# Stage boundaries rearranged in a recurrent-attention and mixture-of-experts layer, and the inverse norms of two projection jobs taken in one stretch on ScalarE

**Profile.** The page is one execution under the profiler, slowest core; times in us unless marked ns, Lnnn a source line. Parts: engine busy times, 40 slices in busy tenths (PEclk is TensorE's granted clock), DMA queues, the critical chain, the costliest instruction groups (busy, mean ns, idle before and its releaser), DMA issues.

```text
span 4625.9 us, 66240 instructions; the slowest of 8 cores (4603.5 to 4625.9 us)
## 1 busy us (share of the span) xinstructions
PE 4179.6 (90%) x19200; PEld 1613.3 (35%) x19200; DVE 2873.6 (62%) x3866; ACT 2634.8 (57%) x3064; POOL 635.7 (14%) x780
## 2 busy tenths in 40 slices
PE   5888888899996999999979888888999989999998
PEld 2322222233332444444433222223333334444443
DVE  5455554677874676767653555546677656666666
ACT  3688888888881222222226888888888711212121
POOL 3323222100000111111112222221000000000110
PEclk8999999999998999999989999999999999999999
DMA  6255741001115465545440000010001243646453
GB/s 144 40 64 72 84 52 46 15 14 42 59 61 166 142 177 169 174 167 177 147 119 8 5 10 5 6 37 1 14 28 37 80 152 132 194 134 196 135 189 120
DMA packets 106689, 418.30 MB, mean 90 GB/s; under 512 B 15792, under 2 KB 15792, under 8 KB 96304
## 3 DMA queue, kind: packets, MB, share of 16 engines
q0 software_dynamic: 62176, 287.68, 23.8%
q1 hardware_dynamic: 44176, 126.38, 8.9%
HBM read 418.04 MB, written 72.88 MB: 106 GB/s over the span
## 4 chain that ended last, share of the span: by engine, by line
PE 71%; DVE 12%; issue 7%; ACT 5%; DMA 4%; DVEq 0%; SPq 0%; ACTq 0%; POOL 0%; POOLq 0%
PE ps L891 18%; PE ps L789 17%; PE ps L774 9%; PE ps L922 9%; PE ps L769 5%; DVE r L1296 3%; ACT r L1035 3%; PE ps L713 3%; PE ps L897 2%; PE ps L906 2%; PE ps L937 2%; DVE r L1292 2%; DVE r L1291 2%; DMA r<-wfb 2%; PE ps L701 2%
## 5 line engine op out<-in xcount | busy, mean ns | idle before, releaser
L1035 ACT ACTIVATE r<-ps 128x1024 bf16<-128x1024 f32 x2048 | 1981.1, 1023 | 287.7 <-PE ps L789 176.7
L789 PE MATMUL ps<-r 128*128 128x512 bf16 x4096 | 1188.6, 382 | 78.0 <-DVE r L1296 77.2
L891 PE MATMUL ps<-r 128*128 128x512 bf16 x4096 | 938.7, 383 | 64.5 <-DVE r L1475 34.9
L774 PE MATMUL ps<-r 128*128 128x512 bf16 x2048 | 607.4, 378 | 23.1 <-ACT r L1035 20.1
L1069 ACT ACTIVATE r<-ps 128x512 f32<-128x512 f32 x256 | 152.9, 597 | 820.2 <-PE ps L897 816.1
L891 PEld LDWEIGHTS ps<-r 128*128 128x128 bf16 x4096 | 401.2, 99 | 554.4 <-issue 87.2
L789 PEld LDWEIGHTS ps<-r 128*128 128x128 bf16 x4096 | 360.2, 98 | 528.9 <-issue 223.1
L769 PE MATMUL ps<-r 64*128 64x512 bf16 x2048 | 401.3, 387 | 108.3 <-ACT r L1035 107.4
L922 PE MATMUL ps<-r 128*128 128x512 bf16 x2048 | 484.6, 380 | 0.8 <-DVE r L1446 0.8
L645 POOL DMA_DIRECT2D r<-wfb x256 | 135.2, 529 | 2531.6 <-PE ps L906 1553.7
L1303 DVE RECIPROCAL r<-r 128x512 f32<-128x512 f32 x128 | 428.1, 3345 | 0.7 <-DVE r L1348 0.4
(11 more groups left out here) (135 smaller groups left out, 3808.6 us busy)
## 6 DMA issues: line engine op xcount, KB each, us to landing
r<-wfb POOLq DMA_DIRECT2D x256, 608.0 KB, 4.6
r<-w2b POOLq DMA_DIRECT2D x64, 1024.0 KB, 7.1
r<-x SPq DMA_DIRECT2D x96, 512.0 KB, 6.1
wfb<-wf POOLq DMA_DIRECT2D x32, 608.0 KB, 7.7
ssp<-r SPq DMA_DIRECT2D x32, 512.0 KB, 3.0
r<-ssp SPq DMA_DIRECT2D x32, 512.0 KB, 6.7
out<-r SPq DMA_DIRECT2D x32, 512.0 KB, 4.2
w2b<-w POOLq DMA_DIRECT2D x8, 1024.0 KB, 15.4
```

Of the source, the lines that this page charges most:

```text
L774: mm = e.matmul(pair(r)[:, 512 * h:512 * (h + 1)], kp[u % 2][h][:, 128 * c:128 * (c + 1)], qp[u % 2][h], start=True, stop=True)
L789: mm = e.matmul(acc[h], v[:, c, 64 * h:64 * h + 128], att[t % 4][:, 512 * h:512 * (h + 1)], start=(c == 0), stop=(c == NT - 1))
L891: e.matmul(pair(r)[:, 512 * br:512 * (br + 1)], w[:, D * br + 128 * c:D * br + 128 * (c + 1)], nx[n][:, :, c, :], start=(c == 0), stop=False)
L1035: e.activation(att[t % 4], pair(r), AF.Exp).then_inc(pair_free[r[0]], 2)
```

**Starting point.**

| what | value |
|---|---|
| median of 3 runs | 4627.66 us |
| runs | 4620.91, 4627.66, 4783.05 us |
| profiled execution, its own time | 4627.5 us |
| span of the slowest core (6) in it | 4625.9 us |
| PE (TensorE matmul) busy | 4179.6 us, 90% |
| DVE (VectorE) busy | 2873.6 us, 62% |
| ACT (ScalarE) busy | 2634.8 us, 57% |
| POOL (GpSimd) busy | 635.7 us, 14% |
| mean granted TensorE clock, core 6 | 0.978 of full speed |
| chain that ended last | PE 71%, DVE 12%, issue 7%, ACT 5%, DMA 4% |

**Task.**

```python
xn = layernorm(x)                                  # [16, 2048, 1024]
# recurrent attention, 16 heads of 64 columns
h = layernorm(xn) * ln_w + ln_b
q, k, v = (h @ Wq + bq), (h @ Wk + bk), (h @ Wv + bv)
q, k = q / norm(q), k / norm(k)                    # per head
state = q
for _ in range(2):                                 # two steps
    state = softmax(state @ k.T) @ v               # per head
s = xn + state @ Wo + bo
# feed-forward part: 8 experts, 2 of them per token, as low-rank changes of one base
t = xn * rsqrt(mean(xn * xn) + eps) * norm_w
weights = top2(softmax(t @ gate_w.T))
act_e = silu(t @ w1.T + 2 * (t @ a1_e.T) @ b1_e.T) * (t @ w3.T + 2 * (t @ a3_e.T) @ b3_e.T)
g = silu(sum_e weights_e * (act_e @ w2.T + 2 * (act_e @ a2_e.T) @ b2_e.T))
out = x + s * g
```

**Patch.** Inverse norms. Before, each job's logarithm and exponential (128x512 each) were taken when its sum of squares was there, at key tiles 6 and 10 of a unit. Now the jobs 7+2u and 8+2u are taken together at key tile 10, by one logarithm and one exponential over 128x1024. The matrix passes of the unit's second job, one at each of tiles 6 to 13, are now 1, 3, 3 and 1 at tiles 8, 11, 12 and 13, those of tiles 11 and 12 ahead of the scores.

End of a unit. VectorE first copies both accumulators whole to SBUF and then frees them; what followed in PSUM (denominators moved across partitions, bias times denominator added) is now done in SBUF.

Step 1 to feed-forward part. The last 8 halves of the residual are loaded early into buffers of their own (`tx`), and their sums ahead of the end; the first low-rank product (`low_rank_in(0)`) and `select(0)` move up between the last halves; the first weights of the feed-forward part wait for the last spreading of the values instead of the last values product.

Entry of the first sequence. Tile buffers are doubled, weight loads come later, values products trail by four tiles, and the early jobs follow the transposes. Entry of the second sequence: Wv is laid out by halves, the first 8 values products use the first half alone, and the jobs begin at the ninth.

```diff
 def job_passes(step, u, c):
-    j = 8 + 2 * u + (c >= 6)
-    if step == 1 or j >= NJ:
-        return None
-    if c < 2:
-        return j, range(4 * c, 4 * c + 4)
-    if 6 <= c < 14:
-        return j, range(c - 6, c - 5)
-    return None
+    j = 8 + 2 * u + (c >= 8)
+    passes = {0: range(0, 4), 1: range(4, 8), 8: range(0, 1), 11: range(1, 4), 12: range(4, 7), 13: range(7, 8)}
+    return (j, passes[c]) if step == 0 and c in passes and j < NJ else None
+
+def inverses(step, u):
+    return [j for j in (7 + 2 * u, 8 + 2 * u) if step == 0 and j < NJ]
...
+def ready_at(u):
+    ns = [u - NPAIR] if u >= NPAIR else []
+    if u >= 26:
+        ns.append(u - 2)
+    if u in (27, 29):
+        ns.append(30 + (u - 27) // 2)
+    return ns
+LATE = 24
+
 def early_jobs(b, i):
     if b == 0:
-        if i == NT:
-            return [6, 7]
-        if i >= 4 and i % 4 < 2:
-            return [2 * (i // 4) - 2 + i % 4]
-        return []
-    if i == 0:
+        return {NT - 4: [0, 1], NT - 3: [2], NT - 2: [3], NT - 1: [4], NT: [5, 6, 7]}.get(i, [])
+    if i == 8:
         return [0, 1]
-    return [i // 2 + 1] if i % 2 == 0 and i <= 12 else []
+    return [i - 7] if 8 < i <= 14 else []
+
+def value_parts(b, i):
+    return [(i, 0), (i, 1)] if b == 0 else [(2 * (i % 8), i // 8), (2 * (i % 8) + 1, i // 8)]
...
+                if u == 25:
+                    e.wait_ge(d_mm, 2 * NT * b + 16)
+                    for n in range(LATE, NU):
+                        i, cols = n // 2, slice(512 * (n % 2), 512 * (n % 2 + 1))
+                        e.dma_start(out=tx[n - LATE], in_=x_h[b, 128 * i:128 * (i + 1), cols]).then_inc(tx_ld, 16)
...
-                e.wait_ge(x_ld[1], 16)
+                e.wait_ge(x_ld[0], 16)
+                e.wait_ge(c_rows, 48)
                 for h in range(2):
                     e.dma_start(out=wv[:, half * h:half * (h + 1)], in_=wv_h[:, half * h:half * (h + 1)]
-                                ).then_inc(wv_ld, 16)
+                                ).then_inc(wv_ld[h], 16)
...
                 for h in range(2):
                     e.wait_ge(o_mm, NFQ * b - KG * (1 - h))
                     e.dma_start(out=wv[:, half * h:half * (h + 1)], in_=wvb[:, half * h:half * (h + 1)]
-                                ).then_inc(wv_ld, 16)
-                    if h == 0:
-                        e.wait_ge(h_act, 2 * NFQ * b)
-                        slices_in(0)
-                        slices_in(1)
+                                ).then_inc(wv_ld[h], 16)
+                e.wait_ge(h_act, 2 * NFQ * b)
+                slices_in(0)
+                slices_in(1)
...
             e.wait_ge(w_cv, 16 * 41)
-            e.wait_ge(av_mm, NX * (b + 1))
+            e.wait_ge(v_rdy, (NPAIR + NU) * (b + 1))
...
+                first = j is not None and c in (11, 12)
+                if first:
+                    project(*j)
                 if t + 2 < NX:
                     sims(t + 2)
...
-            for d in range(NU - NPAIR - 1, NU):
+            for d in range(LATE - 1, NU):
                 out_claim(d)
                 out_project(d, range(ND))
+                if d == LATE - 1:
+                    low_rank_in(0)
...
-                q = sums_at(step, u, c - 3)
-                if q is not None:
-                    inverse(q)
+                js = inverses(step, u)
+                if js and c == 10:
+                    freed(e, sums_place(b, js[-1]))
+                    e.activation(rqs(js), rqs(js), AF.Ln).then_inc(j_ln, len(js))
+                if js and c == 10:
+                    e.wait_ge(j_ln, NJ * b + js[-1] + 1)
+                    e.activation(rqs(js), rqs(js), AF.Exp, scale=-0.5).then_inc(j_rs, len(js))
...
             def sums_out(step, u):
                 e.wait_ge(av_mm, NT * (g + 1))
                 e.wait_ge(a_fin, g)
-                e.tensor_copy(dens[0:64, :], acc[0][64:128, :])
-                e.tensor_copy(dens[64:128, :], acc[1][0:64, :]).then_inc(a_den, 1)
-                e.wait_ge(a_den, g + 1)
-                for h in range(2):
-                    rows = slice(64 * h, 64 * h + 64)
-                    mm = e.scalar_tensor_tensor(avs[rows, :], dens[rows, :], bqk[rows, 16 + p:17 + p],
-                                                acc[h][rows, :], op0=ALU.mult, op1=ALU.add)
-                mm.then_inc(a_av, 1)
+                e.tensor_copy(avs, acc[0])
+                e.tensor_copy(second, acc[1]).then_inc(a_av, 1)
+                e.wait_ge(a_av, g + 1)
+                e.tensor_copy(dens[0:64, :], avs[64:128, :]).then_inc(a_den, 1)
+                e.tensor_copy(dens[64:128, :], second[0:64, :]).then_inc(a_den, 1)
+                e.wait_ge(a_den, 3 * g + 1)
+                e.tensor_copy(avs[64:128, :], second[64:128, :]).then_inc(a_den, 1)
 
             def divided(step, u):
+                e.wait_ge(a_den, 3 * g + 3)
+                e.scalar_tensor_tensor(avs, dens, bqk[:, 16 + p:17 + p], avs, op0=ALU.mult, op1=ALU.add
+                                       ).then_inc(a_sum, 1)
                 e.reciprocal(rden, dens).then_inc(a_rec, 1)
...
             sums_out(1, NU - 1)
+            out_half(LATE - 1)
             divided(1, NU - 1)
-            for n in range(NU - NPAIR - 1, NU):
-                if n >= NU - NPAIR:
-                    out_ready(n)
+            select(0)
+            for n in range(LATE, NU):
                 out_half(n)
```

More of the change, by code:

```diff
@@ L117, in rotation_order @@
                 if i >= 1:
[L118 to L121, removed]
+                    use_at(5, "G", b, i - 1)
+                if 4 <= i < NT:
+                    use("V", b, i - 4)
             elif i < NT:
+                for j in early_jobs(b, i):
+                    use("J", b, j)
+                use("V", b, i)
+        for i in range(NT - 4, NT):
+            if b == 0:
                 for j in early_jobs(b, i):
@@ L252, in build_program, with x2_of, nx_buf, nxs_of @@
     nxs = r5(28672, D, BF16)
+    x2d, nxd, nsd = (r4(2048 * n, D, BF16) for n in range(3))
+    def x2_of(b, i):
+        return x2d if b == 0 and i % 2 else x2b
+    def nx_buf(b, i):
+        return nxd if b == 0 and i % 2 else nxb
+    def nxs_of(b, i):
+        return nsd if b == 0 and i % 2 else nxs
     mk = r5(12800, 128, F32)
@@ L267, in build_program @@
     rden = r4(20480, 512, F32)
+    second = rden
     raw = [r4(22528 + 2048 * n, 512, F32) for n in range(2)]
     sqb = [r4(26624 + 1024 * n, 512, BF16) for n in range(2)]
-    rq = [r4(28672 + 2048 * n, 512, F32) for n in range(2)]
+    rqb = r4(28672, 1024, F32)
+    rq = [rqb[:, 512 * n:512 * (n + 1)] for n in range(2)]
     nrm = [r4(32768 + 1024 * n, 512, BF16) for n in range(NQ)]
@@ L284, in build_program @@
     bobc = r0(28672, D, F32)
+    tx = [r1(4096 * n, 512, F32) for n in range(NU - LATE)]
     nx = [r2(8192 * n, 4 * D, BF16).rearrange("p (i c t) -> p i c t", i=4, c=ND) for n in range(2)]
@@ L314, in sem @@
         return nc.alloc_semaphore(name)
-    pair_free = [sem(f"pair_free{n}") for n in range(5)]
+    pair_free = [sem(f"pair_free{n}") for n in range(6)]
     def freed(e, r):
@@ L352, in build_program @@
     t_mm = sem("t_mm")
-    nx_st = [sem(f"nx_st{b}") for b in range(NB)]
+    nx_st = [[sem("nx_st0"), sem("nx_st1")], [sem("nx_st2")]]
     v_mm = sem("v_mm")
@@ L425, in tile_stored, with late_stored, half_of, tokens_stored @@
     def tile_stored(e, b, i):
-        e.wait_ge(s_st[i % 3], 16 * (dx_before[i % 3] * b + i // 3 + 1))
+        e.wait_ge(s_st[i % 3], 16 * (4 * b + i // 3 + 1))
+    def late_stored(e, b):
+        e.wait_ge(tx_st, 16 * (NU - LATE) * (b + 1))
+    def half_of(n):
+        return tx[n - LATE] if n >= LATE else dx[n // 2 % 3][:, 512 * (n % 2):512 * (n % 2 + 1)]
+    def tokens_stored(e, b):
+        for st in nx_st[b]:
+            e.wait_ge(st, 16 * NT // len(nx_st[b]))
     def job(j):
@@ L440, in sp_program @@
                     e.dma_start(out=xt[0][i % 7], in_=x_h[0, 128 * i:128 * (i + 1), :]).then_inc(x_ld[i % 7], 16)
-                    if i == 1:
+                    if i == 0:
                         for n, dst in enumerate((lnwbc, lnbbc, nwbc)):
                             e.dma_start(out=dst, in_=rows_h[n, :].partition_broadcast(128)).then_inc(c_rows, 16)
+                    if i == 2:
                         e.dma_start(out=bqk, in_=bqk_h).then_inc(c_bqk, 16)
[L445 to L450, removed]
+                    if i >= 7:
+                        tokens_out(i - 7)
+                for i in range(NT - 7, NT):
+                    tokens_out(i)
             e.wait_ge(g_v, 13 * (b + 1) + NT * (b + 1))
@@ L475, in sp_program @@
                 e.dma_start(out=dx[i], in_=x_h[b, 128 * i:128 * (i + 1), :]).then_inc(dx_ld[i], 16)
-            e.wait_ge(nx_st[b], 16 * NT)
-            for u in range(NU + NPAIR + 2):
+            tokens_stored(e, b)
+            for u in range(NU + 1):
                 if b + 1 < NB and u % 2 == 0 and u < NU:
@@ L494, in sp_program @@
```

(125 more changed lines are left out.)

108 lines of the change are left out of this document (54 added, 54 removed).

**Predicted.** It took TensorE and ScalarE, both nearly full, to stop each other in step 0, and TensorE to stand still at stage boundaries. Terms 50 + 15 + 25 + 15 + 15 + 20 = 140 us; 4628 - 140 = 4488 us, between 4430 and 4560.

**Outcome.** The edit saved 3.5% of the run time.

The changed kernel takes 4462.31 us (median), the kernel before on the same chip 4624.6 us: ratio 0.9648, 95% interval 0.9627 to 0.967. Single runs took 4457.86, 4460.96 and 4463.66 us against 4620.91, 4621.54 and 4627.66 us. Runs in which one die was over 1% longer at a lower clock count in the medians but in no ratio or list of runs, and for the kernel with both unit parts undone the stage lengths are those of cores 0 to 3, since the other die was 0.6% longer in its traced run. The forecast of 4488 us (4430 to 4560) holds the time.

A forecast was written before the change was run, and what follows sets the result against it.

The forecast's parts named there:

- the boundaries: Stage boundaries, where TensorE stands still: 25 and 15 us at step 1's ends, 15 us second entry, perhaps 20 us first.
- step 0's units with jobs: Step 0: 0.9 us of 2.1 us of TensorE waits per unit to go, 28 units x 2 sequences, 50 us.
- the units without jobs: Units without jobs, some 13 per sequence: about 0.6 us gained each at their start, 15 us.
- step 1's rest: Step 1 once output projections run: bound by TensorE's own work, so no gain.
- The first, residual tiles reloaded: Ends of step 1: residual tiles were reloaded; loading early, together with early weights, takes back 25 us and 15 us.
- The second reason, weights coming late: Ends of step 1: weights came late; loading early, together with residual tiles, takes back 25 us and 15 us.
- the 15.3 us load: Second entry: the chain stands 15.3 us in a load; values products on half of Wv hide it, 15 us.
- The first entry's 20 us: First 50 us: fewer loads ahead of first tiles and double buffers give perhaps 20 us, partly paid back by later jobs.
- The strongest counter-case: Single 2 us ScalarE stretch stops TensorE 1 us more than saved per unit, late jobs eat entry's gain: about 4629 us.

**Why the prediction was right, and where its terms were off.**

The time lay inside the range and 26 us below the point forecast (4488 against 4462 us). The main cause of the measured outcome is two things: the stage boundaries, and the earlier release of the accumulators at the end of each attention unit. With everything inside the units put back as it was, the kernel still took 4533 to 4541 us in three of its four runs, some 86 us less than the 4621 to 4628 us before: that is the boundaries. The other 76 us come from the units, and putting the old reading of the accumulators back alone cost 50.7 us of them (4513.0 against 4462.3 us). Putting the inverse norms apart again, one of the two parts that the change is named for, cost nothing (4458.8 us; ratio 0.9636, interval 0.9614 to 0.9658, against 0.9648): the boundaries and the early release alone reach the whole gain.

That the sum came so near is in part luck. By the stage lengths one term was 21 us too large (step 0's units with jobs), and three were too small by 63 us together (the units without jobs, step 1's rest, the boundaries).

**Boundaries: right in kind, under-sized.** Forecast 75 us in all; measured by stages 47.3 us at the two ends of step 1, 16.1 us at the second entry, 32.8 us at the first, 96 us, of which the feed-forward parts and the end gave 5 us back.

At the ends of step 1 the forecast named two reasons. The first, residual tiles reloaded, agrees with the traces: VectorE waited 25.8 and 14.1 us there for these loads before and not at all after, and the two ends gained 30.3 and 17.0 us. The early loads were not undone by themselves, nor were the low-rank product and the selection that moved up. The second reason, weights coming late, does not stand: before, the waits view shows TensorE on no load of weights there, and with the first weights again waiting for the last values product the stretch stayed at 26.4 and 27.4 us. After the change TensorE reaches the weights behind 15.7 us of output products, and then still waited 4.2 us in the waits view for the next ones.

At the second entry the forecast was that values products on half of Wv hide the 15.3 us load. That load is a residual tile for the last additions of the feed-forward part, which VectorE does before it reads the first job's product. In the kernel before, the jobs were TensorE's first work in the entry; it did one and a half of them and then stood, waiting for the first job's squares, which are taken from what VectorE had read (who <- whom: us in total, times, longest):

```profile
PE ps L721 <- POOL r L552: 16.6, 1, 16.6
```

After, it has eight values products to do first, and its wait for the first job's squares is 1.5 us. The 16.1 us gained are about what this wait lost. Which share the halves of Wv and the later jobs have was not tried separately.

The first entry's 20 us were put down to fewer loads and double buffers, with the jobs at the end paying some back. Undone alone, the order of loads cost 4.1 us and the double buffers 7.7 us. The order of work, the jobs at the end included, paid nothing back as a whole: putting it back cost 7.0 us.

**Step 0's units with jobs: over-sized.** The forecast took 0.9 us of 2.1 us of waits per unit, 50 us; 28.8 us came, 0.51 us per unit. The step that failed is that the gains of two parts were taken together almost as if they added: some 0.4 us of ScalarE's time by the joined norms and the 0.57 us wait at the unit's start. Alone, each part gave about that: against the kernel with both undone (569.0 and 565.8 us) the 28 units were 0.38 us a unit shorter with the joined norms alone and 0.54 us with the early copies alone, but only 0.50 us with both. TensorE's waits per unit fell from 2.1 us to 1.8 with the joined norms alone, to 1.65 with the early copies alone, and only to 1.6 with both. The parts are substitutes. TensorE still stands 1.60 us per unit behind the joined stretch of 2 x 1.06 us of ScalarE, about as long as behind two stretches of 2 x 0.62 us (1.65 us with the norms apart). Why the second part finds nothing left to remove, the runs do not show; that ScalarE and TensorE are both near full there is an argument only. The forecast's 0.4 us saved on ScalarE per unit is there, 4 x 0.62 against 2 x 1.06 us, and buys nothing once the accumulators are read early; with the old reading the joined norms are worth some 24 us (4513.0 against 4533 to 4541 us). The Trainium skill, "VectorE: DVE Perf Modes", section "The TRN2 errata", holds that ScalarE pays a fixed extra latency per instruction on SBUF sources; the trace agrees, with 2 x 0.62 - 1.06, about 0.18 us saved per instruction fewer.

**Units without jobs: under-sized.** Forecast 15 us; measured 17.3 us in the last 4 units of step 0 and 20.5 us in the first 9 of step 1, of which 12.2 and 19.8 us were lost again with the old reading of the accumulators. The forecast priced the 0.57 us that TensorE waited at a unit's start. The accumulators come free 1.5 us sooner (2 x 0.68 us instead of 2 x 0.69 + 2 x 0.75 us), and in the last 4 units ScalarE, which is the limit there, then runs through: they took 65.7 us, 64 exponentials at 1.03 us, which is what one exponential lasts.

**Step 1 with output projections: missed.** The forecast was no gain, because the stage was taken to be bound by TensorE's own work; TensorE was busy 98% there. The stage fell from 399.4 to 389.9 us and from 398.7 to 389.6 us, and with the old reading of the accumulators it went back to 400.3 and 399.3 us. Here are 350 us of that stage, before and then after (busy us and instructions of PE, PEld, DVE, ACT, POOL, then clock, DMA share, GB/s):

```profile
1000.00:1350.00 350.00, 343.47 (x1492) 127.93 (x1491) 276.66 (x425) 311.76 (x322) 0.00 (x0) 1.00 0.15 52
```

```profile
950.00:1300.00 350.00, 348.12 (x1526) 132.18 (x1524) 294.63 (x483) 318.70 (x331) 0.00 (x0) 1.00 0.21 59
```

Busy time rose by 1.4% while the matmuls in the window rose by 2.3%: the busy share hid part of the standstill. Of the some 8 us that 34 more matmuls are worth, the waits view names 5.0 us, TensorE behind VectorE's reading of the accumulators before and not after:

```profile
PE ps L789 <- DVE r L1296: 5.0, 20, 0.2
```

The other 3 us had been counted as busy. The Trainium skill, "Perfetto Trace Analysis", section "Identifying the Most-Contended Engine", says that matmul busy time is a poor measure of how near TensorE is to its limit; the trace agrees, with a 98% stage that still gave 2.4%. VectorE's added copies (3 x 0.42 us per unit) cost nothing that the stage lengths show: it was busy 295 of 350 us.

**The strongest counter-case did not come.** It was that one long stretch of ScalarE would stop TensorE 1 us more per unit than it saved, and the jobs behind the first entry eat its gain. TensorE's single standstill is 1.60 us where the two it replaced were 1.57 us, and the entry with the jobs at its end was 32.8 us shorter.

**What to carry to other kernels.**

Do not add up the gains of two parts that remove waits of the same loop: undo each alone and both together. Here putting back the old reading of the accumulators cost 50.7 us, putting the inverse norms apart nothing, and both together 76 us. When an accumulator blocks the next unit, copy it whole to SBUF and release it first, and do the arithmetic later, even if the copying engine's work grows. Count instructions per window before calling an engine full; a stage in which TensorE was busy 98% still gave 2.4%.

**What the runs showed of the hardware that was not expected.**

In the first entry of the traced run of the changed kernel, six cores had the full granted clock while two cores of one die were held at 0.81 from 53 to about 242 us. Rows of core 1, then of core 2, of the view by stretches (stretch, its length, busy us and instructions of PE, PEld, DVE, ACT, POOL, then granted clock, DMA share, GB/s):

```profile
52.00:152.00 100.00, 86.28 (x592) 43.02 (x590) 62.30 (x158) 59.79 (x82) 42.17 (x29) 1.00 0.26 72
```

```profile
52.00:152.00 100.00, 95.95 (x570) 47.23 (x577) 60.08 (x155) 58.30 (x78) 38.37 (x26) 0.81 0.28 77
```

Core 2 was busier and did less: 570 instead of 592 instructions. The records of cores 2 and 3 show 0.8125 as a constant, but for one short stretch of core 2 at the lower level; it lies between the two levels of 1.2 and 2.4 GHz. Those two cores reached their first exponential at 159 to 160 us instead of 152 to 153, and their first 28 units took 559 to 560 us instead of 552: about 14 us. What that is worth at the end is open: core 3 became the slowest of the run with 4459.3 us, but core 2 ended at 4442.3, below the median core. The Trainium skill, "TensorE: Matmul & The Clock Gate", section "Seeing it yourself", names such a state at 13/16 of the clock, 1.95 GHz, and says that it takes a whole die; the level agrees, but here cores 0 and 1 of the same die stayed at 1.00 in that stretch. The traces hold three more such stretches, each of one pair of cores: cores 0 and 1 of this run, for 31 to 49 us within its last 75, and in the traced run with both unit parts undone cores 4 and 5 from 53 to 497 us, while 6 and 7 had 1.00, and cores 6 and 7 from 4258 us nearly to the end.

In the kernel before, with its idle gaps, all eight cores showed 0.80 to 0.86 in the same 100 us as a mean of the two levels in turn. With the denser entry six cores had the full clock: part of the entry's gain may be the clock's, how much was not separated. Cores 2 and 3 give a size: the changed entry took 7 us longer at 0.81. With the old order of work put back the eight cores showed 0.88 to 0.91 there, so its 7.0 us may be the clock's in part; with the old loads or single buffers they showed 0.97 to 1.00.
